# First cross attention of a decoder: score products over 64 rows of the array, value products over 64 columns

**Profile.** The page is one execution under the profiler, slowest core; times in us unless marked ns, Lnnn a source line. Parts: engine busy times, 40 slices in busy tenths (PEclk is TensorE's granted clock), DMA queues, the critical chain, the costliest instruction groups (busy, mean ns, idle before and its releaser), DMA issues. The chain is left out here.

```text
span 1916.0 us, 28878 instructions
## 1 busy us (share of the span) xinstructions
PE 1668.4 (87%) x9738; PEld 1118.3 (58%) x9738; DVE 1034.5 (54%) x2072; ACT 957.3 (50%) x2807; POOL 253.7 (13%) x441
## 2 busy tenths in 40 slices
PE   7766599789999799779998799789998899889986
PEld 5553144367887534358886433368886533478875
DVE  4554577175555477176555386176555575345543
ACT  3524056565543256566543256566543266555542
POOL 2011010031111110121111200131110200111111
PEclk9877599899999799899999799899999899889997
DMA  6346420040410110050400200050400300000000
GB/s 214 165 171 136 76 97 2 12 105 8 86 23 6 61 57 2 14 111 1 101 8 9 101 15 3 13 111 1 102 7 9 113 2 3 2 1 1 7 9 9
DMA packets 64439, 94.45 MB, mean 49 GB/s; under 512 B 8215, under 2 KB 58444, under 8 KB 61436
## 3 DMA queue, kind: packets, MB, share of 16 engines
q1 hardware_dynamic: 64294, 92.55, 18.1%
HBM read 59.64 MB, written 32.83 MB: 48 GB/s over the span
## 5 line engine op out<-in xcount | busy, mean ns | idle before, releaser
L1294 DVE TENSOR_REDUCE mxp<-bank 128x1 f32<-128x512 f32 (+3 forms) x608 | 379.1, 659 | 175.2 <-PE bank L975 136.0
L1170 ACT ACTIVATE U<-bank 128x512 f32<-128x512 f32 (+3 forms) x768 | 323.3, 495 | 203.9 <-PE bank L1003 150.7
L1238 ACT ACTIVATE prob<-bank,neg 128x77 f32<-128x77 f32 x1024 | 248.4, 342 | 132.4 <-DVE neg L1381 130.1
L973 PE MATMUL bank<-KS,QS 128*128 128x512 bf16 (+3 forms) x768 | 234.6, 350 | 64.2 <-DMA KS<-scr_parts 35.6
L1000 PE MATMUL bank<-QS,KS 128*128 128x512 bf16 (+3 forms) x768 | 211.3, 334 | 43.3 <-issue 16.9
L1247 ACT COPY probT<-bank 128x512 f32<-128x512 f32 (+1 forms) x192 | 97.9, 521 | 221.3 <-PE bank L1105 220.3
L973 PEld LDWEIGHTS bank<-KS,QS 128*128 128x128 bf16 x768 | 76.6, 102 | 223.3 <-DVE mxp L1294 130.2
L1343 DVE TENSOR_TENSOR cur<-bank,cur 128x256 f32<-128x256 f32 x128 | 54.2, 423 | 269.1 <-PE bank L1055 268.8
L942 POOL TENSOR_SCALAR norms<-norms 128x1 f32<-128x1 f32 x120 | 29.0, 242 | 1262.2 <-DVE norms L1339 1261.6
L1381 DVE TENSOR_REDUCE neg<-bank 128x4 f32<-128x308 f32 x256 | 120.9, 474 | 91.0 <-PE bank L1055 87.9
L1014 PE MATMUL bank<-U,V 128*17 128x512 f32 (+3 forms) x1536 | 160.4, 491 | 0.0
(11 more groups left out here) (169 smaller groups left out, 2475.5 us busy)
## 6 DMA issues: line engine op xcount, KB each, us to landing
scr_parts<-U SPq DMA_DIRECT2D x32, 384.0 KB, 2.8
QS<-scr_parts SPq DMA_DIRECT2D x32, 256.0 KB, 5.2
KS<-scr_parts SPq DMA_DIRECT2D x32, 256.0 KB, 4.9
cur<-in_x SPq DMA_DIRECT2D x5, 1024.0 KB, 5.9
scr_VW<-c_VW SPq DMA_DIRECT2D x4, 1280.0 KB
VW<-scr_VW SPq DMA_DIRECT2D x4, 1280.0 KB, 13.1
scr_A<-c_A SPq DMA_DIRECT2D x4, 1232.0 KB
A<-scr_A SPq DMA_DIRECT2D x4, 1232.0 KB
```

What stands on the lines that cost most here:

```text
L973: last = pe.matmul(o[:, c:c + w], QS[:, h, i * P:(i + 1) * P], KS[:, h, k0:k0 + w], start=True, stop=not diag)
L1170: act.activation(probs[:, k % 2, hd, n0:HALF], sT_ps[n % 3][:, n0:HALF], ACT.Exp).then_inc(exp_done, 1)
L1238: last = act.activation(prob[k][:, h * M:(h + 1) * M], sc_ps[i][:, r * M:(r + 1) * M], ACT.Exp, bias=neg16[:, k, h:h + 1])
L1294: return dve.reduce_max(mxp[:, part, hd:hd + per, i], o[:, 0:per * w].rearrange("p (h n) -> p h n", h=per), AX.X)
```

**Old kernel.**

| what | before |
|---|---|
| time, median of 3 runs | 1915.32 us (1915.0 to 1919.28) |
| span of the profiled execution | 1916.0 us |
| TensorE matmul busy | 1668.4 us (87%) |
| TensorE weight loads busy (they overlap matmuls) | 1118.3 us (58%) |
| VectorE busy | 1034.5 us (54%) |
| ScalarE busy | 957.3 us (50%) |
| GpSimd busy | 253.7 us (13%) |

**Reference program.**

```python
def _mha_cross(q_in, kv_in, in_w, in_b, out_w, out_b):
    B, S, D = q_in.shape
    M = kv_in.shape[1]
    H, Dh = (N_HEADS, D // N_HEADS)          # 16 heads of 16
    wq, wk, wv = jnp.split(in_w, 3, axis=0)
    ...
    q = (q_in @ wq.T + bq).reshape(B, S, H, Dh).transpose(0, 2, 1, 3)
    k = (kv_in @ wk.T + bk).reshape(B, M, H, Dh).transpose(0, 2, 1, 3)
    v = (kv_in @ wv.T + bv).reshape(B, M, H, Dh).transpose(0, 2, 1, 3)
    scores = jnp.einsum('bhqd,bhkd->bhqk', q, k) / jnp.sqrt(jnp.float32(Dh))
    p = jax.nn.softmax(scores, axis=-1)
    out = jnp.einsum('bhqk,bhkd->bhqd', p, v).transpose(0, 2, 1, 3).reshape(B, S, D)
    return out @ out_w.T + out_b
```

**Modification.** The keys K0 keep, for each bank's four heads, only the 64 rows of those heads: banks 0 and 2 use rows 0 to 63 of the array, banks 1 and 3 rows 64 to 127. The values are cut into four quarters of 64 output columns, 13 pieces of 128x64 instead of 11 of 128x128, and the pieces of two quarters are issued in turns, one to columns 0 to 63 of the array, one to columns 64 to 127. The prologue builds these shapes, and their loads from DRAM shrink with them.

```diff
-V0_PIECES = [(0, c) for c in range(5)] + [(1, c) for c in range(4, NCH)]
+BC = HM // 4
+HP = P // 2
+QUARTERS = [[c for c in range(NCH) if c * P < (q + 1) * BC and (c + 1) * P > q * BC] for q in range(4)]
+V0_PIECES = [(q, c) for q in range(4) for c in QUARTERS[q]]
 NV0 = len(V0_PIECES)
...
                     def k0_blocks(u):
                         for f in range(KD):
-                            last = dve.tensor_tensor(K0[u][:, f, :, :], kv0[:, 0, f, turn * 2 + u, :].unsqueeze(1).broadcast_to([P, 8, M]),
-                                                     heads, ALU.mult)
+                            for half in range(2):
+                                r = slice(half * HP, (half + 1) * HP)
+                                last = dve.tensor_tensor(K0[u][r, f, :, :], kv0[r, 0, f, turn * 2 + u, :].unsqueeze(1).broadcast_to([HP, 4, M]),
+                                                         head_of[r, half * 4:half * 4 + 4].unsqueeze(2).broadcast_to([HP, 4, M]), ALU.mult)
...
-                            p0, p1 = c + (c > 4), c + 1 + (c >= 4)
-                            both = ps[n % 8][:, 0 if c <= 4 else P:2 * P if c >= 4 else P]
-                            dve.tensor_copy(V0T[u][:, p0:p1, :].rearrange("p c n -> p (c n)"), both).then_inc(ev_dve, 1)
+                            mine = [x for x, (_, cc) in enumerate(V0_PIECES) if cc == c]
+                            for x in mine:
+                                q = V0_PIECES[x][0]
+                                last = dve.tensor_copy(V0T[u][:, x, :], ps[n % 8][:, q * HP:(q + 1) * HP])
+                            last.then_inc(ev_dve, 1)
...
-        K0, V0T = sb("K0", [P, KD, 8 * M]), sb("V0T", [P, NV0, P])
+        K0, V0T = sb("K0", [P, KD, BC]), sb("V0T", [P, NV0, HP])
...
                             if s == "SC0":
-                                pairs = [(q0T[:, i // 2, :], K0[:, i // 2, i % 2 * BC:(i % 2 + 1) * BC])]
+                                half = slice(i % 2 * HP, (i % 2 + 1) * HP)
+                                pairs = [(q0T[half, i // 2, :], K0[half, i // 2, :])]
...
                             for f in range(KD):
-                                chunks = [(x, c) for x, (half, c) in enumerate(V0_PIECES) if half == f]
-                                for n, (x, c) in enumerate(chunks):
-                                    last = pe.matmul(o[:, f * P:(f + 1) * P], V0T[:, x, :], probT[:, c, :], start=n == 0, stop=n == len(chunks) - 1)
+                                pieces = [[(x, c) for x, (q, c) in enumerate(V0_PIECES) if q == 2 * f + half] for half in range(2)]
+                                for n in range(max(map(len, pieces))):
+                                    for half in range(2):
+                                        if n < len(pieces[half]):
+                                            x, c = pieces[half][n]
+                                            last = pe.matmul(o[half * HP:(half + 1) * HP, f * P:(f + 1) * P], V0T[:, x, :], probT[:, c, :],
+                                                             start=n == 0, stop=n == len(pieces[half]) - 1)
                             last.then_inc(ready, 1)
```

More of the change, by code:

```diff
@@ L48 @@
 NCH = -(-(HM + 1) // P)
-V0_PIECES = [(0, c) for c in range(5)] + [(1, c) for c in range(4, NCH)]
+BC = HM // 4
+HP = P // 2
+QUARTERS = [[c for c in range(NCH) if c * P < (q + 1) * BC and (c + 1) * P > q * BC] for q in range(4)]
+V0_PIECES = [(q, c) for q in range(4) for c in QUARTERS[q]]
 NV0 = len(V0_PIECES)
-BC = HM // 4
 BANKS = 4
@@ L307, in context_operands @@
         two = lambda n, shape, d=F32: [sb(f"c_{n}{u}", shape, d) for u in range(2)]
-        K0, V0A, V0B, V1 = two("K0", [P, KD, 8, M]), two("V0A", [P, 5 * P]), two("V0B", [P, 6 * P]), two("V1", [P, len(spans), P])
-        A1, V0T, VW1 = two("A1", [P, KD, HM]), two("V0T", [P, NV0, P]), two("VW1", [P, NCH, D])
+        K0, V0A, V0B, V1 = two("K0", [P, KD, 4, M]), two("V0A", [P, 5 * P]), two("V0B", [P, 6 * P]), two("V1", [P, len(spans), P])
+        A1, V0T, VW1 = two("A1", [P, KD, HM]), two("V0T", [P, NV0, HP]), two("VW1", [P, NCH, D])
         crow = w["wk1"][:].rearrange("p k n -> p (k n)")[0:1, 0:HM]
@@ L1416, in program @@
     scr = {
-        "K0": nc.dram_tensor("scr_K0", (B, P, KD * 8 * M), F32, kind="Internal").ap(),
-        "V0T": nc.dram_tensor("scr_V0T", (B, P, NV0 * P), F32, kind="Internal").ap(),
+        "K0": nc.dram_tensor("scr_K0", (B, P, KD * BC), F32, kind="Internal").ap(),
+        "V0T": nc.dram_tensor("scr_V0T", (B, P, NV0 * HP), F32, kind="Internal").ap(),
         "A1": nc.dram_tensor("scr_A1", (B, P, KD * HM), F32, kind="Internal").ap(),
```

**Forecast.** TensorE was taken to bound the tile phase: 25 us from the values, less 12 for lone scores, plus 7 for pairs, gave 20 us. Three quarters let through made 15 us, to 1900 us, range 1882 to 1919.

**Effect.** Change in run time: +0.61%.

The changed kernel takes 1929.24 us (1929.0 to 1930.66) where the kernel before, measured beside it, takes 1917.3 us: 1.0061 times as long, with an interval of 1.0046 to 1.0076. It became slower by about 12 us. The profiled execution spans 1927.2 us against 1916.0.

A forecast was written before the change was run, and what follows sets the result against it.

The forecast's parts named there:

- That TensorE sets the pace in the tile phase: Tile phase: TensorE is busy 96.12 of 100 us, VectorE 55.06, ScalarE 42.89, so a shorter TensorE block shortens the phase.
- The values, 25 us saved: Value blocks (PV0): seven rounds of half-wide pieces take 1.74 us instead of 2.53, saving 0.79 a tile over 32 tiles.
- The price of a lone score product: A score product alone between other blocks gains nothing and pays 0.13 us for entering and leaving the tiled mode.
- What a pair gains: Two neighbouring score products may run together, saving 0.52 - 0.13 = 0.39 us a pair; 7 us for 19 pairs.
- How many stand alone: Of the 128 score products, an estimated 90 stand alone (12 us lost) and 19 pairs stand together (7 us won).
- That neighbours run together: Two score products next to each other on TensorE may run side by side, saving 0.39 us.
- Three quarters of the saving let through: Of 20 us of TensorE time saved, 15 us reach the kernel, as the static order suits a longer PV0.
- The prediction's own case for a slower kernel: 64-column value tiles do not overlap (15 us), every lone score pays the switch (12 us): about 1942 us; slower had 0.15.

**Why the prediction was wrong.**

**The main cause.** The change is two changes whose effects nearly cancel. The values in two 64-column tiles made the kernel 24 us faster when they were run alone (1896.9 us, 0.9874 times the kernel before). The scores over 64 rows made it 36 us slower when they were run alone (1957.2 us, 1.0185 times). Both together came out at 1929.2 us, 12 us slower, where 1900 was predicted. The scores lose because 107 of the 128 score products stand alone between products over the full array: such a block took 0.713 us where it had taken 0.519, and with what the blocks beside it lost the scores cost 33.9 us of TensorE time at full clock in the trace of the kernel with them alone.

**That TensorE sets the pace in the tile phase: right.** VectorE and ScalarE are busy for the same time before and after, while TensorE's busy time in the four tile phases rose by 8.6 us and the phases by 11.8.

**The values, 25 us saved: right for the block alone.** The 26 half-wide records take 1.65 us from start to next start instead of 2.53; the forecast was 1.74. Summed over the trace the blocks fell by 25.8 us. That two column tiles run side by side had been read off the self attention's 32-column tiles, and it held for 64 columns. What the prediction left out is that the blocks beside a value block pay here too: the record ahead of it grew by 0.09 us and the one behind by 0.10 (medians, the values changed alone), some 6 us for 32 tiles.

**The price of a lone score product: the step that failed.** The prediction gave it 0.13 us for the switch into the 64-row tiles and out of them, taken from the extra time of one block in the self attention, four heads' values in 32-column tiles. That number holds only what is left over inside the block, by one way of counting, and misses what the blocks on either side lose. Measured, a lone score block grew by 0.19 us, the record ahead of it by 0.09 and the one behind by 0.10: 0.39 us, three times the price. The trace of the kernel before already showed the part ahead, just before the block that the 0.13 came from:

```profile
708.87 0.22 PE L1003 MATMUL bank<-identb,mask 128*128 128x128 bf16 x1
708.93 0.59 PE L973 MATMUL bank<-KS,QS 128*128 128x512 bf16 x2
...
709.58 0.22 PE L1003 MATMUL bank<-identb,mask 128*128 128x128 bf16 x1
709.73 0.41 PE L1014 MATMUL bank<-U,V 128*17 128x128 f32 x8
```

The same mask product takes 0.06 us to its successor inside the stream (708.87) and 0.15 us ahead of the 32-column tiles (709.58); over the whole trace at full clock the medians are 0.056 and 0.149. The Trainium skill, "TensorEngine Tiling (Array Packing)", section "Key Properties", states that changing the tiling mode drains TensorE. The traces agree that each switch costs: a transposition between two 64-row products takes 0.37 us to its successor instead of 0.22. They also show that the weight load no longer runs ahead at a switch: the first load of a lone score product started 0.11 us ahead of its product over 128 rows (median) and 0.002 us ahead over 64, and the first load of the block behind it 0.26 and 0.002 us.

**What a pair gains: too high.** The prediction gave two neighbours 0.52 - 0.13 = 0.39 us. With all score products in pairs a pair's own block took 0.32 us less over 64 rows than over 128, and with the blocks beside it some 9 us were left for 64 pairs, about 0.14 us a pair.

**How many stand alone: the second step that failed.** The prediction estimated 90 lone products and 19 pairs; the trace of the kernel before has 107, nine pairs and a triple. At the predicted prices this count alone would have made the net loss of the scores about 10 us instead of 5; the measured price makes it 33.9.

**That neighbours run together: right, and tested.** With the schedule changed so that all score products come in pairs, 64-row products took 0.72 us a pair against 1.04 over 128 rows, and the kernel 1892.3 us against 1900.4 for the same order with 128 rows. So 64-row products are not slow in themselves; being alone is what costs. The intervals of these two times overlap, so the size of this gain is less sure than its block times; and the new order itself cost about as much, since the values changed alone, in the old order, stand at 0.9874 times the kernel before and these pairs at 0.9877.

**Three quarters of the saving let through: right by luck.** The prediction took a quarter off its sum of TensorE time, because the static order was made for a longer values product. In the profile with the values alone, TensorE's records at full clock give 17.7 us, less half clock gives 12.9 more, and 10.6 us of new idle time take some back: 20 us in all, of 25 in the blocks. The prediction had the idle time, but neither the price in the neighbouring blocks nor the clock, and no run shows whether the change or chance brought that part of the clock.

**The prediction's own case for a slower kernel**, 1942 us, rested first on 64-column tiles that do not overlap, which was to cost 15 us, and only then on 12 us for lone score products. The column tiles did overlap; it was the lone scores that made the kernel slower, at nearly three times that figure.

**The clock: partly open.** In the first three tile phases TensorE waits 5.9 to 7.6 us for the next self attention's keys, and its granted clock falls to half. In the profile after it stayed at half for 17.1, 17.1 and 13.7 us from there, against 6.8 three times before. With the 12 score products behind that wait put back to 128 rows, the kernel took 0.9963 times the kernel before, 19 us less than the change, and the stretch was 6.8 us again; but with only these 12 over 64 rows it took 1907.7 us, 11 us more than with the values alone, and the stretch was no longer than there. Over the whole span, records at half clock hold only some 2 us more after the change than before. So the clock moves single kernels by some microseconds, by a way that these runs do not settle; it is not needed for the main cause, since the scores alone lose 33.9 us at full clock.

**What to carry to other kernels.**

Count a smaller array tile by blocks, not by products: what is gained is overlap between neighbours, what is paid is the entry and exit of the block, here 0.3 to 0.4 us and half of it in the blocks beside it, so a lone product in a row tile lost here. Before cutting rows, read from the timeline who stands next to whom, and count what moving the products together costs: here the new order took back what the pairs gained. A price of entry and exit is read from the blocks on either side as well as from the block. Where a change has two parts with separate operands, run each alone: here a gain of 24 us was hidden behind a loss of 36.

**What the runs showed of the hardware.**

- A lone f32 product over 64 rows, 308 columns, between full-array products: 0.713 us from start to next start against 0.519 over 128 rows. Two neighbours on the two halves of the rows: 0.720 us together.
- Thirteen f32 products of 64 columns, in turns on the two column halves: 1.65 us, against 2.53 for eleven of 128 columns. Their 26 weight loads of 137 ns each, 3.56 us in all, fit into these 1.65 us, so loads overlap as well.
- The blocks beside a row-tiled block pay too: a transposition between two of them took 0.37 us instead of 0.22, a feed-forward block 1.92 instead of 1.72.
- A weight load runs ahead of its product within full-array work, 0.11 us before a lone score product over 128 rows, but starts with its product (0.002 us ahead) on the way into a row-tiled block and out of it.
